# A scaling pass over x: four consecutive rows on each partition instead of four interleaved tiles

## What was changed

A group's rows are laid on the partitions in another order: partition p holds rows 4p to 4p + 3 of the group, next to each other in DRAM and in the buffer, so that a load or a store has one piece of 4 KB for each partition where it had four of 1 KB. Loads and stores use the same order, so `xr_d` is what it was. The last group has one whole tile and one of 84 rows, whose transfers keep their pieces of 1 KB.

```diff
@@ load_x
-                e.dma_start(XS[:, k, 0:n, :], x[a * P:(a + n) * P, :].rearrange("(t p) d -> p t d", p=P)).then_inc(xs_in[k], 16)
+                e.dma_start(XS[:, k, 0:n, :].rearrange("p t d -> p (t d)"), x[a * P:(a + n) * P, :].rearrange("(p t) d -> p (t d)", p=P)).then_inc(xs_in[k], 16)
@@ store_x
-                    e.dma_start(xr_d[g * GT * P:(g * GT + n) * P, :].rearrange("(t p) d -> p t d", p=P), XS[:, k, 0:n, :]).then_inc(xs_st[b], 16)
+                    e.dma_start(xr_d[g * GT * P:(g * GT + n) * P, :].rearrange("(p t) d -> p (t d)", p=P), XS[:, k, 0:n, :].rearrange("p t d -> p (t d)")).then_inc(xs_st[b], 16)
```

## What the kernel has to compute

```python
x = x + segment_sum((layernorm(x) @ W)[src] * edge_weight[:, None], dst) + b
n = layernorm(x)
rw = router(mean(n))                      # two of eight experts for all nodes
y = sum(rw[e] * (gelu(n @ W1[e] + b1[e]) @ W2[e] + b2[e]) for e in top2)
x = x + layernorm(y + n) * gamma + beta
```

## Where the time went without the edit

| | |
|---|---|
| median of 3 runs | 2429.4 us |
| profiled execution: its own time | 2427.27 us |
| profiled execution: span | 2424.9 us |
| TensorE busy | 2204.9 us (91%) |
| GpSimd busy | 1614.1 us (67%) |
| ScalarE busy | 1168.0 us (48%) |
| VectorE busy | 1030.4 us (42%) |
| first matmul of the edges | 86.72 us |
| loads of x, issue to landing, 512 KB | 12.4 us median |

### One profiled run, no edit

One profiled execution on the slowest core, in us unless ns is written; L12 is line 12 of the kernel. 1 busy time (PEld: TensorE's weight loads), 2 busy tenths in 40 slices (PEclk: granted clock), 3 DMA queues, 4 the chain that ended last, 5 costly groups with the idle time before them and its releaser, 6 DMA issues. The chain is left out here.

```text
span 2424.9 us, 40839 instructions
## 1 busy us (share of the span) xinstructions
PE 2204.9 (91%) x9799; PEld 1698.5 (70%) x9800; DVE 1030.4 (42%) x2967; ACT 1168.0 (48%) x3163; POOL 1614.1 (67%) x1627
## 2 busy tenths in 40 slices
PE   2488899999999999999899999899989979999998
PEld 1367667777676766666676677677766767998897
DVE  7784223232223222232322332232321245888896
ACT  3577756765555554344434333232242116565663
POOL 6677777777777777777777777777777751333432
PEclk9999999999999999999999999999999989999999
DMA  9955555657666655555556556555555542233321
GB/s 344 336 164 166 155 182 167 186 167 246 182 183 184 186 173 177 180 173 173 170 171 186 184 174 189 165 177 184 176 171 182 182 134 88 100 105 127 118 77 59
DMA packets 237296, 414.72 MB, mean 171 GB/s; under 512 B 36227, under 2 KB 154806, under 8 KB 237160
## 3 DMA queue, kind: packets, MB, share of 16 engines
q0 software_dynamic: 75008, 204.90, 28.3%
q1 hardware_dynamic: 161720, 206.10, 26.4%
q10 hardware_dynamic: 432, 2.40, 0.3%
HBM read 332.61 MB, written 80.65 MB: 170 GB/s over the span
## 5 line engine op out<-in xcount | busy, mean ns | idle before, releaser
L533 POOL DMA_INDIRECT G<-xr_d,SRC x1467 | 1391.8, 949 | 446.9 <-issue 295.2
L1024 DVE TENSOR_SCALAR OH<-CST,DL,WR 128x128 f32<-128x128 f32 x1564 | 567.8, 369 | 1274.4 <-PE ps L1337 978.1
L1337 PE MATMUL ps<-G,OH 128*128 x3128 | 745.1, 392 | 107.1 <-DVE OH L1024 79.7
L1337 PEld LDWEIGHTS ps<-G,OH 128*128 128x128 f32 x3128 | 597.0, 195 | 265.6 <-issue 189.3
L1327 PE MATMUL ps<-W2u,H 128*128 128x256 f32 x1792 | 409.5, 388 | 18.9 <-issue 17.9
L1327 PEld LDWEIGHTS ps<-W2u,H 128*128 128x128 f32 x1792 | 342.8, 194 | 85.1 <-issue 39.4
L1316 PE MATMUL ps<-YU,W1u 128*128 128x512 f32 x896 | 394.0, 592 | 1.5 <-issue 1.1
L1316 PEld LDWEIGHTS ps<-YU,W1u 128*128 128x128 f32 x896 | 170.2, 190 | 192.4 <-issue 183.6
L733 ACT ACTIVATE YE<-ps 128x512 f32<-128x512 f32 x112 | 66.8, 596 | 471.9 <-PE ps L1327 471.9
L726 ACT ACTIVATE H<-ps,b1a 128x512 f32<-128x512 f32 x224 | 153.8, 687 | 208.0 <-PE ps L1316 207.8
L612 ACT ACTIVATE OHX<-OHT,WR 128x128 f32<-128x128 f32 x194 | 67.4, 393 | 224.3 <-PE ps L1337 224.3
(11 more groups left out here) (204 smaller groups left out, 2339.1 us busy)
## 6 DMA issues: line engine op xcount, KB each, us to landing
W1u<-in_W SPq DMA_DIRECT2D x56, 512.0 KB
W2u<-in_W SPq DMA_DIRECT2D x56, 512.0 KB, 4.8
y_d<-YE SPq DMA_DIRECT2D x56, 512.0 KB, 5.5
G<-xr_d,SRC POOLq DMA_INDIRECT x1467
x_d<-X SPq DMA_DIRECT2D x98, 128.0 KB
yt_d<-YT SPq DMA_DIRECT2D x98, 128.0 KB, 2.3
XR<-in_x SPq DMA_DIRECT2D x97, 128.0 KB, 3.0
XS<-in_x SPq DMA_DIRECT2D x24, 512.0 KB, 12.4
```

The costliest lines, as they stand in the source:

```text
L533: e.indirect_dma_start(out=G[0:rows(s), s % RING, :], out_offset=None, in_=x if s < FRESH else xr_d, in_offset=bass.IndirectOffsetOnAxis(a ...
L1024: e.tensor_scalar(OH[:, s % OHR, :], iota, DL[:, s:s + 1], WR[:, s + 1:s + 2], ALU.is_equal, ALU.mult).then_inc(s_oh, 1)
L1337: e.matmul(ps[:, 0, 0:D], OH[:, r, :], Gf[:, bass.ds(g + r * D, D)], start=False, stop=True, skip_group_check=True).then_inc(s_main, 1)
```

## Expected

GpSimd's gathers were taken to bound the kernel, with one stall hanging on DMA of x; loads 5.5 us and stores 1 us sooner gave 2429.4 - 6.5 = 2422.9, predicted as 2423 us, range 2415 to 2432.

## Timing with the edit

The kernel needs nearly the same time, 0.26% less.

With four neighbouring rows on each partition the kernel takes 2425.3 us (median of 9 runs, 2421.6 to 2426.9) against 2431.75 us of the kernel before in the same comparison: ratio 0.9974, 95% interval 0.9964 to 0.9984, or 6.4 us less.

| | before | after |
|---|---|---|
| VectorE's wait for group 18 | 9.26 us | 2.82 us |
| first matmul of the edges | 86.72 us | 80.38 us |
| GpSimd's stall | 10.16 us | 3.48 us |
| first gather behind it | 107.81 us | 101.33 us |
| last gather | 1980.43 us | 1977.93 us |

The account below looks back on a forecast made before the run.

Parts of the forecast that it names:

- VectorE's wait for group 18: VectorE idle 9.26 us until the load of x's group 18 landed; predicted to shrink to about 3 us.
- GpSimd's stall: 10.16 us ahead of the gather at 107.81 us: ring of gathered rows full, TensorE had not freed a slot.
- GpSimd sets the pace, and a microsecond off its stall is one off the end: Behind the preamble, one gather every 1.25 us until 1980.43 us; shortening the one real stall gains about 10 us at most.
- The stall hangs on group 18 through VectorE, ScalarE and TensorE: TensorE waited until 104.61 us for ScalarE scaling x; upstream VectorE waited 9.26 us for group 18, issued at 66.02 us only.
- Loads give 5.5 us, stores 1 us: Loads of 18 groups, about 38 us at 248 GB/s, shrink by a seventh; eight stores, already at 370 to 390, gain little.
- If the issue runs further ahead as well, the whole 9.3 us go: Upside case: earlier issue of x's transfers would remove all of VectorE's wait, 9.3 us, instead of 6.5 us.
- Larger pieces could crowd out the gathers and the early tables: Slower case: 64 gathers at 1.5 instead of 1.25 us cost 16, stall absorbs 10, about 2435 us; slower 0.10.

## Review

### Why the prediction was right

The main cause: the DMA engines were full, and moving x in and out in pieces of 4 KB instead of 1 KB raised what the queue of these transfers moves from 253 to 295 GB/s beside the gathers; group 18 of x came in 6.4 us sooner, VectorE's wait for it fell from 9.26 to 2.82 us, and GpSimd's only stall fell from 10.16 to 3.48 us. GpSimd's gathers set the pace of the kernel, so its time fell by 6.4 us (2431.75 to 2425.3, ratio 0.9974, interval 0.9964 to 0.9984). The forecast was 6.5 us off a start of 2429.4 us, the median of three runs; that the nine runs gave 2431.75 is nearly the whole of its 2.4 us to the measured time. The gain is 0.26%, within the 0.3% that the prediction held likeliest (0.48).

- *GpSimd sets the pace, and a microsecond off its stall is one off the end.* Right, as closely as the times can tell. With the change in place and 6.6 us of unused work put on VectorE ahead of group 18, the stall was 9.67 us and the kernel as slow as before (ratio 0.9996, 0.9987 to 1.0006); against the same kernel without that work, 5.6 us more stall cost 5.2 us.
- *The stall hangs on group 18 through VectorE, ScalarE and TensorE.* Right: first edge matmul 6.3 us earlier, TensorE's release by ScalarE 6.5 us, the gather behind the stall 6.5 us.
- *Loads give 5.5 us, stores 1 us.* Right in size, in part by luck. With the loads alone in 4 KB, VectorE's wait was 4.13 us and the stall 5.15 us, so the loads give 5.1 us; with the stores in 4 KB too they were 3.31 and 4.10 us, so the stores give 0.8 to 1.1 us. The sum for the loads had two errors that about cancel. It guessed all traffic at 403 GB/s, and the slices of the loads reached 368 to 393. And it let the loads gain only in the proportion of all traffic, while the gathers beside them stayed near 100 GB/s and nearly the whole rise fell to the loads and stores: up to the issue of group 18 all traffic rose by 10%, from 358 to 394 GB/s, but theirs by 17%, from 253 to 295. By the first the 38 us that the prediction gave the loads of 18 groups would have shrunk by 3.5 us, by the second by 5.4 us. The stores were taken to be nearly at their limit, but all traffic between 45 and 66 us rose from 371 to 410 GB/s.
- *If the issue runs further ahead as well, the whole 9.3 us go.* This step missed. The issue did run ahead: SyncE began the stores at 39.5 us instead of 47.8. It brought nothing. With the stores held until 48.96 us the load of group 18 still went out at 59.82 us (60.55 in the same kernel without the hold), and the kernel was no slower (2420.5 against 2422.1 us on the same chip). Stores issued early only stood behind the loads in a queue whose engines were full. That the stores were also quicker to issue (9.28 us for eight, 16.75 before) was not tested apart from the pieces; that the loads of the kernel before landed 12.4 us after an issue every 2.1 us speaks for the engines as the limit.
- *Larger pieces could crowd out the gathers and the early tables.* They did not: GpSimd ran into its stall at 97.85 us (101.33 less 3.48) with the change and at 97.65 us before, so 69 gathers went out at the same 1.25 us. VectorE's first work on the edge tables began at 17.35 against 17.29 us.

That there is a cost for each piece is borne out by the size between: with 2 KB the load slices ran at 357 to 377 GB/s (340 to 350 with 1 KB), the stall was 6.41 us, and the kernel was 3.6 us faster than before (ratio 0.9986, 0.9976 to 0.9995).

The Trainium skill, page "DMA: Bandwidth & Descriptors", section "Why small descriptors are slow (HBM only)", gives such a cost: about 3 bus cycles for each packet beside one cycle for every 32 bytes. As an estimate from that page, 1 KB would take 35 cycles and 4 KB 131, so pieces of 4 KB would take 6% fewer cycles a byte. The trace agrees in kind: the queue of the loads and stores took 41.4 instead of 49.0 us of one engine's time for a megabyte, 16% less. Not all of it can be the pieces' own cost, as the gathers, whose pieces did not change, took 42.9 instead of 46.1, 7% less. Set against them, about 9% is left, still more than the page's 6%. What the rest of the difference is, the runs do not show.

### What to carry to other kernels

When the engines of the DMA are full and the order of a transfer's rows is free, let each partition take neighbouring rows, so that one piece is several rows; going from 1 KB to 4 KB gave the queue 17% more bytes a second here, and 2 KB gave 62 to 66% of the shorter wait and stall. Price it not by the bytes but by the wait it shortens: only the part of the pass ahead of one reused buffer counted, and the stall behind it, 10 us, was the ceiling. If an issue block gets shorter, ask whether the queue behind it is empty before counting that as time.

### What was not expected of the hardware

GpSimd's pace differs a little from one execution to the next: the median gather took 946 or 949 ns, over 1,467 gathers some 4 us, more than half of the effect studied. From the first gather behind the stall to the last it was 1872.6 us and 1875.8 us in two profiles of the kernel before (the second with one register load written in another form), 1876.6 us in that of the kernel after and 1872.3 us with pieces of 2 KB. The pair of profiles of before and after alone showed 2.2 us of the 6.4.

With one core running, loads, stores and gathers together moved 400 to 417 GB/s for several slices in a row. The Trainium skill, page "DMA: Bandwidth & Descriptors", section "Where 436 GB/s comes from", puts the bound of transfers between HBM and SBUF at about 358 GB/s, half of what a stack gives to its two cores, and that of the fabric at 435. With this core alone the trace goes beyond the first and in no slice of 5.5 us reaches the second.
